# Part of a score-maximum stage and a projection moved to other slots of a software-pipelined attention and expert kernel

## The chip, the cores and the metric

The kernel runs on one core of a Trainium2 chip. The metric is the device time of one execution in microseconds (us), here the median of three runs of the kernel before: 494.87 us (494.33 to 495.47).

## What is computed

Sixteen sequences of 256 tokens with 128 features go through causal attention with 16 heads of 8 features, a layer norm, a residual and a second norm, then through a mixture of 14 experts of which each token uses two, and a last norm. Cut to what matters here:

```python
qkv = target @ w_qkv                                  # per batch: 256 x 128 by 128 x 384
scores = einsum('bhqd,bhkd->bhqk', q, k) / sqrt(8)    # causal
attn = softmax(scores)
x = proj(attn @ v) + resid                            # layer norm; + x; layer norm
logits = x @ gate_w.T                                 # 14 experts, the best two of each token
out = w0 * expert0(x) + w1 * expert1(x)               # gelu MLP of 256 features
x = layernorm(x + clip(x + out))
```

## The kernel before

The attention part is a pipeline written out by hand. The loop runs over t from 0 to 21; body t works on several batches at once, and each body has eight slots, u = 0 to 7. Every engine walks through the same slots and has its own program order; semaphores tie them together. In body t:

- Batch t is read in: its tokens are turned (`turn_x`, L1580) into G, ScalarE copies them (L884), `project` (L1588) makes queries and keys in G, and these float32 values are split into three bf16 parts: the high part by ScalarE (L890), the rest by VectorE (`split`, L1059), the middle part by ScalarE (L899), the low part by GpSimd (L799). The SP queue sends every part to its place in `q_stack` and `k_stack`, where the scores are later one bf16 matmul with 64 rows.
- Batch t - 2 gets its row maxima: six units (`M_UNITS`). TensorE fills 1024 columns of PSUM with scores (L1536, masks L1542) and VectorE reduces them (L1227). The tiles `M_both` and `S[1]` take turns. At u = 7 the maxima are turned (L1641), ScalarE negates them (L936, L947), and SP sends them into the stack.
- Batch t - 3 (at u = 2 to 7, pairs 0 to 5) and batch t - 4 (at u = 0 and 1, pairs 6 and 7) get their scores (L1498, masks L1506) in the single tile `S[0]`, and ScalarE the exponentials (L879), one for each pair of heads; GpSimd cuts off the diagonal of pairs 3 to 6 (L765). TensorE multiplies by the values (L1561) at u = 2, 3, 5 and 7.
- Batch t - 4 is normalised (L1236, L1242), turned and projected; y is made at the end of the body (L1352).
- Batch t - 5 has its first norm (L1252, L1272, L1294, L1305), second norm (L1314, L1319, then four small operations of GpSimd up to L758, then ScalarE's L923), and its gate (L1340 to L1345).
- Batch t - 6: the places of its rows are counted (the rank matmuls L1679 to L1684, row numbers L1259), and GpSimd scatters them with four indirect DMAs (L792), at u = 2 to 5.

From body 19 on, the tiles of the experts follow. The steps that matter below are the maxima and their reductions, turn_x and project, split, the three splits' places on ScalarE and GpSimd, and what stands beside them in each slot.

## Time and profile before

| | us |
|---|---|
| median of 3 runs | 494.87 |
| lowest, highest | 494.33, 495.47 |
| profiled execution | 491.78 |
| its span | 490.0 |
| busy in the span: TensorE, VectorE | 370.4 (76%), 322.0 (66%) |
| busy: GpSimd, ScalarE | 290.2 (59%), 260.4 (53%) |

All rows below are of the one profiled execution. Times count from the start of its span. PE is TensorE (PEld its weight loads), DVE VectorE, ACT ScalarE, POOL GpSimd, SP SyncE with its DMA queue. "remote" as a releaser means that the trace doesn't tell which instruction ended the wait.

### The profile page before, as it was taken

How to read it: one execution, taken by the hardware profiler on the slowest of the kernel's cores; microseconds unless marked ns; L12 is line 12 of the kernel's file. 1: busy time of each engine (PE TensorE's matmuls, PEld its weight loads, DVE VectorE, ACT ScalarE, POOL GpSimd, SP SyncE). 2: the span in 40 equal slices, each digit the busy share in tenths (PEclk: the TensorE clock that was granted, in tenths of full speed). 3: DMA queues.
4: the chain of work that ended last, by engine and by line, in shares of the span. 5: the costliest groups of instructions: out<-in, count | busy, mean ns of one | idle time of the engine just before them, and what ended most of it. 6: DMA issues, size and time to landing. Idle time of an engine off the chain costs nothing. (4 is left out here: it accounts for less than half of the span.)

```text
span 490.0 us, 12841 instructions
## 1 busy us (share of the span) xinstructions
PE 370.4 (76%) x4145; PEld 270.7 (55%) x4145; DVE 322.0 (66%) x1056; ACT 260.4 (53%) x624; POOL 290.2 (59%) x455
## 2 busy tenths in 40 slices
PE   5678998778788789788886887676677677879770
PEld 3455555445455455555544446565566567766670
DVE  6965777876686586677769635633546666762396
ACT  2146676557557556657765466342436444453054
POOL 7513468668667757767756156767465555656171
PEclk9779999999999899889989578876789988889895
DMA  5433433433333333243302311222322223220663
GB/s 132 114 80 85 108 106 96 119 101 87 101 102 95 87 108 96 79 119 85 102 24 60 47 51 43 67 65 72 119 82 68 65 67 79 75 79 8 202 208 107
DMA packets 72974, 44.02 MB, mean 90 GB/s; under 512 B 13233, under 2 KB 68931, under 8 KB 72796
## 3 DMA queue, kind: packets, MB, share of 16 engines
q1 hardware_dynamic: 66650, 33.11, 25.7%
q0 software_dynamic: 4640, 9.36, 5.9%
q10 hardware_dynamic: 1618, 0.73, 0.6%
q8 instruction: 34, 0.56, 0.5%
q14 instruction: 32, 0.26, 0.2%
HBM read 18.54 MB, written 12.36 MB: 63 GB/s over the span
## 5 line engine op out<-in xcount | busy, mean ns | idle before, releaser
L879 ACT ACTIVATE probs<-S 128x768 f32<-128x768 f32 x128 | 104.1, 813 | 74.9 <-remote 32.3
L746 POOL DMA_INDIRECT results<-tile_rows x77 | 77.3, 1004 | 57.0 <-DVE tile_rows L1098 36.8
L792 POOL DMA_INDIRECT sorted_rows<-x,row_no x64 | 65.6, 1025 | 32.8 <-DVE row_no L1259 18.8
L1498 PE MATMUL S<-q_stack,k_stack 64*128 64x256 bf16 (+1 forms) x512 | 45.5, 258 | 30.6 <-ACT probs L879 30.0
L1227 DVE TENSOR_REDUCE row_max<-S 128x4 f32<-128x1024 f32 (+1 forms) x48 | 58.5, 1219 | 13.1 <-remote 7.1
L1227 DVE TENSOR_REDUCE row_max<-M 128x4 f32<-128x1024 f32 (+1 forms) x48 | 58.3, 1214 | 11.1 <-PE M L1542 11.0
L1561 PE MATMUL O<-probs,flat 128*32 128x256 f32 (+1 forms) x1024 | 59.3, 352 | 1.7 <-DVE row_chosen L1276 1.7
L765 POOL TENSOR_SCALAR_AFFINE_SELECT probs<-probs 128x256 f32<-128x256 f32 x104 | 40.0, 410 | 13.2 <-ACT probs L879 12.9
L799 POOL TENSOR_TENSOR flat<-rest,flat 128x512 bf16<-128x512 f32 x16 | 18.5, 1158 | 46.6 <-ACT flat L899 26.9
L1498 PEld LDWEIGHTS S<-q_stack,k_stack 64*128 64x128 bf16 x512 | 17.3, 97 | 51.6 <-ACT probs L879 43.9
L1561 PEld LDWEIGHTS O<-probs,flat 128*32 128x32 f32 x1024 | 28.0, 114 | 25.5 <-issue 10.5
L869 ACT ACTIVATE hT<-S,q_stack 128x128 f32<-128x128 f32 x78 | 25.3, 373 | 20.9 <-PE S L1607 11.7
L1340 DVE MAX8 top_v_all<-M 128x8 f32<-128x14 f32 x32 | 4.2, 171 | 45.2 <-PE M L1647 39.3
L869 ACT ACTIVATE hT<-S,k_stack 128x128 f32<-128x128 f32 x76 | 24.7, 372 | 15.1 <-PE S L1607 7.5
L1607 PE MATMUL S<-rows_t,k_stack 128*128 128x128 f32 x152 | 29.6, 329 | 2.6 <-issue 1.8
L1607 PE MATMUL S<-rows_t,q_stack 128*128 128x128 f32 x156 | 27.0, 301 | 0.9 <-issue 0.7
L1607 PEld LDWEIGHTS S<-rows_t,k_stack 128*128 128x128 f32 x152 | 25.8, 240 | 3.1 <-issue 3.1
L1089 DVE COPY q_stack<-experts 128x642 f32 x39 | 22.1, 570 | 7.4 <-issue 3.9
L1614 PE MATMUL M<-k_stack,hT 128*128 128x128 f32 x132 | 22.9, 300 | 4.2 <-DVE tile_rows L1098 2.8
L1089 DVE COPY k_stack<-experts 128x642 f32 x38 | 22.3, 589 | 4.1 <-DVE tile_rows L1098 2.7
L1614 PE MATMUL M<-q_stack,hT 128*128 128x128 f32 x116 | 21.8, 319 | 4.2 <-DVE tile_rows L1098 4.1
L1607 PEld LDWEIGHTS S<-rows_t,q_stack 128*128 128x128 f32 x156 | 23.1, 213 | 1.8 <-issue 1.7
(271 smaller groups left out, 911.2 us busy)
## 6 DMA issues: line engine op xcount, KB each, us to landing
q_stack<-flat SPq DMA_DIRECT2D x96, 64.0 KB
k_stack<-flat SPq DMA_DIRECT2D x85, 64.0 KB
tile_rows<-sorted_rows SPq DMA_DIRECT2D x77, 64.5 KB
experts<-in_L_ffn_w_dram SPq DMA_DIRECT2D x28, 128.0 KB
xin<-in_L_attn_target_dram SPq DMA_DIRECT2D x16, 128.0 KB
xres<-in_L_attn_target_dram SPq DMA_DIRECT2D x16, 128.0 KB
out_dram<-probs SPq DMA_DIRECT2D x8, 256.0 KB, 2.3
q_stack<-results SPq DMA_DIRECT2D x7, 256.0 KB, 3.1
```

Of the source, the lines that this page charges most:

```text
L746: pool.indirect_dma_start(results, bass.IndirectOffsetOnAxis(ap=y_rows[:, slot, D:ROW].bitcast(U32), axis=0), y_rows[:, slot, 0:D], None, ...
L765: last = pool.affine_select(out=diag, in_=diag, compare_op=ALU.is_ge, fill=0.0, base=0, pattern=[[0, 2], [1, P]], channel_multiplier=-1)
L792: pool.indirect_dma_start(sorted_rows, bass.IndirectOffsetOnAxis(ap=row_no[:, q * 2 * TT + n:q * 2 * TT + n + 1], axis=0), x2[:, q, n % 2, ...
L799: pool.tensor_tensor(part_l[:, r], rest[:, :, :], part_m[:, r], ALU.subtract).then_inc(l_split, 1)
L869: act.activation(hT[:, (s - 2) % HR, f], hidden_of(s - 2, f), ACT.Gelu, bias=expert_now[(s - 2) % XR][:, AT_B1 + f:AT_B1 + f + 1]).then_in ...
L879: act.activation(probs[:, n].rearrange("p (a q) -> p a q", a=2), S[0][:, :].rearrange("p (a q) -> p a q", a=2)[:, :, 0:T + P], ACT.Exp, sc ...
L1089: dve.tensor_copy(expert_now[q], experts[:, bass.ds(e * SIZE, SIZE)]).then_inc(expert_ready, 1)
L1227: dve.tensor_reduce(row_max[:, (r - 2) % R, :, g0:g0 + ng, half], maxima_of[i % 2][:, :].rearrange("p (a h k) -> p a h k", a=2, h=ng), X, ...
L1498: last = pe.matmul(S[0][:, 512 * a + at:512 * a + at + nq], k_stack[rows, b, n, half * P:half * P + P], q_stack[rows, b, n, T - nq:T], sta ...
L1561: last = pe.matmul(O[32 * j:32 * j + 32, T - nq:T], v_flat[:, at:at + 32], probs[:, h // 2, (h % 2) * (T + P) + of:(h % 2) * (T + P) + of ...
L1607: pe.matmul(hidden_of(s - 2, f), expert_now[(s - 2) % XR][:, f * P:f * P + P], rows_t[:, (s - 2) % HR], start=True, stop=True).then_inc(h_ ...
L1614: last = pe.matmul(second(s - 4), hT[:, (s - 4) % HR, f], expert_now[(s - 4) % XR][:, AT_W2 + f * D:AT_W2 + f * D + D], start=(f == 0), st ...
```

## The change

The six maxima units of a batch no longer stand all in body s + 2. Units 0 and 1 move to the last slots (u = 6 and 7) of the body in front; units 2, 3, 4 and 5 stand at u = 0, 1, 2 and 4; none at 3 and 5. Units 0, 1, 3 and 5 use `S[1]`, units 2 and 4 `M_both`. VectorE's reductions move with them: units 0 and 1 behind the second head normalisation of the body in front, ahead of the gate. x's turn moves from u = 1 to 0, its copy from 1 to 0, the projection from u = 2 to 1 (and ahead of the rank matmuls), the high part from 2 to 1, the middle and the low part from 3 to 2, and VectorE's split stands ahead of the reduction of unit 4 instead of behind ys. `m_free` says which earlier reduction must be done before TensorE may write a unit's tile. The core of the diff:

```diff
-        maxima_of = (M_both, S[1])
+        maxima_of = (S[1], S[1], M_both, S[1], M_both, S[1])
...
+        def m_unit(t, u):
+            if u >= 6:
+                return t - 1, u - 6
+            return (t - 2, {0: 2, 1: 3, 2: 4, 4: 5}[u]) if u in (0, 1, 2, 4) else (-1, 0)
+        def m_free(s, i):
+            return NM * s + (0, 1, -1, 2, 3, 4)[i]
...  GpSimd
-                    if u == (0 if early(t) else 3) and on(t):
+                    if u == (0 if early(t) else 2) and on(t):
...  ScalarE: copy of x, high part, middle part
-                    if u == 1 and on(t) and t > 2:
+                    if u == 0 and on(t) and t > 2:
...
-                    if u == (0 if early(t) else 2) and on(t):
+                    if u == (0 if early(t) else 1) and on(t):
...
-                    if u == (0 if early(t) else 3) and on(t):
+                    if u == (0 if early(t) else 2) and on(t):
...  VectorE, in the order of its body
-                reduce(0)
+                reduce(t - 2, 2)
...
-                reduce(1)
+                reduce(t - 2, 3)
...
+                if on(t) and not early(t):
+                    split(t, r)
                 steps(t, 2)
-                reduce(2)
+                reduce(t - 2, 4)
...
-                if on(t) and not early(t):
-                    split(t, r)
-                reduce(3)
...
-                reduce(4)
...
-                reduce(5)
+                reduce(t - 2, 5)
...
                 steps(t, 5)
+                reduce(t - 1, 0)
                 steps(t, 6)
+                reduce(t - 1, 1)
...  TensorE
-                after(pe, m_reduced, NM * (t - 2) + i - 1)
-                to = maxima_of[i % 2]
+                after(pe, m_reduced, m_free(s, i))
+                to = maxima_of[i]
...
-                    if 0 < u < NM and on(t - 2):
-                        maxima(t, r, u)
+                    m, i = m_unit(t, u)
+                    if u > 0 and on(m):
+                        maxima(m, i)
...
-                    if u == 2 and on(t) and t > 2:
+                    if u == 1 and on(t) and t > 2:
                         project(t, r)
...
-                    if u == 1 and on(t) and t > 2:
+                    if u == 0 and on(m):
+                        maxima(m, i)
+                    if u == 0 and on(t) and t > 2:
                         turn_x(t, r, lap)
-                    if u == 0 and on(t - 2):
-                        maxima(t, r, u)
...
-                            pe.wait_ge(m_reduced, NM * (t - 1))
+                            pe.wait_ge(m_reduced, NM * (t - 2) + 5)
```

## Rows read from the trace of the kernel before

**Rows 1.** Grouped waits, 87 to 227 us: who waited for whom, total, times, longest
```profile
ACT probs L879 <- remote: 26.0, 8, 3.4
...
DVE top_v_all L1340 <- PE M L1647: 23.2, 8, 3.3
```

**Rows 2.** Timeline of ScalarE, body 14: start, us, operation [idle before, releaser]
```profile
207.25 0.82 ACT L879 ACTIVATE probs<-S 128x768 f32<-128x768 f32 x1
208.61 0.81 ACT L879 ACTIVATE probs<-S 128x768 f32<-128x768 f32 x1 [0.55 <-PE S L1506]
...
209.97 0.81 ACT L879 ACTIVATE probs<-S 128x768 f32<-128x768 f32 x1 [0.28 <-PE S L1506]
211.03 0.59 ACT L890 CAST flat<-G 128x512 bf16<-128x512 f32 x1 [0.24 <-PE G L1588]
214.95 0.81 ACT L879 ACTIVATE probs<-S 128x768 f32<-128x768 f32 x1 [3.34 <-remote]
215.66 0.61 ACT L899 CAST flat<-rest 128x512 bf16<-128x512 f32 x1
...
219.41 0.81 ACT L879 ACTIVATE probs<-S 128x768 f32<-128x768 f32 x1 [0.86 <-PE S L1498]
220.12 0.87 ACT L923 ACTIVATE x<-ys,centre,rstd 128x128 f32<-128x128 f32 x2
...
222.12 0.81 ACT L879 ACTIVATE probs<-S 128x768 f32<-128x768 f32 x1
...
224.79 0.82 ACT L879 ACTIVATE probs<-S 128x768 f32<-128x768 f32 x1
```

**Rows 3.** Timeline of TensorE, body 14: the projection, the end of maxima unit 3
```profile
209.86 1.13 PE L1588 MATMUL G<-flat,wqk 128*128 128x256 f32 x4
...
211.94 0.28 PE L1542 MATMUL S<-ident_fold,mask_m 64*128 64x128 bf16 x4
```

**Rows 4.** Timeline of VectorE, body 14
```profile
210.71 0.21 DVE L1259 TENSOR_REDUCE row_no<-row_chosen 128x4 uint32<-128x56 f32 x1
...
212.48 0.69 DVE L1059 TENSOR_TENSOR rest<-G,flat 128x512 f32<-128x512 f32 x1
214.15 1.23 DVE L1227 TENSOR_REDUCE row_max<-S 128x4 f32<-128x1024 f32 x1 [0.98 <-remote]
...
219.15 1.23 DVE L1227 TENSOR_REDUCE row_max<-S 128x8 f32<-128x1024 f32 x1 [1.24 <-PE S L1542]
...
220.57 0.29 DVE L1242 TENSOR_TENSOR heads<-G,inv_sum 128x128 f32<-128x128 f32 x1
223.00 0.26 DVE L1340 MAX8 top_v_all<-M 128x8 f32<-128x14 f32 x2 [2.14 <-PE M L1647]
```

**Rows 5.** Timeline of GpSimd, body 14
```profile
211.73 1.09 POOL L792 DMA_INDIRECT sorted_rows<-x,row_no  x1 [1.56 <-DVE row_no L1259]
213.13 0.96 POOL L792 DMA_INDIRECT sorted_rows<-x,row_no  x1 [0.30 <-issue]
...
216.41 1.16 POOL L799 TENSOR_TENSOR flat<-rest,flat 128x512 bf16<-128x512 f32 x1 [2.33 <-DMA q_stack<-flat]
...
218.95 0.20 POOL L758 TENSOR_TENSOR centre<-neg_mean,rstd 128x2 f32<-128x2 f32 x1
219.31 1.07 POOL L792 DMA_INDIRECT sorted_rows<-x,row_no  x1 [0.17 <-issue]
```

**Rows 6.** Timeline of ScalarE, body 5: the exponential of pair 1
```profile
59.87 0.81 ACT L879 ACTIVATE probs<-S 128x768 f32<-128x768 f32 x1 [0.92 <-PE S L1506]
```

**Rows 7.** Timelines of GpSimd and ScalarE, body 10: a single scatter
```profile
148.78 1.07 POOL L792 DMA_INDIRECT sorted_rows<-x,row_no  x1 [0.17 <-issue]
...
150.30 0.81 ACT L879 ACTIVATE probs<-S 128x768 f32<-128x768 f32 x1 [0.78 <-PE S L1498]
```

**Rows 8.** Timeline of bodies 1 and 2: batch 2's projection, a memset of VectorE
```profile
14.24 1.97 PE L1588 MATMUL G<-flat,wqk 128*128 128x256 f32 x4 [0.87 <-DVE flat L1213]
...
15.68 0.91 DVE L1217 MEMSET q_stack<- 128x1024 uint32 x1 [0.16 <-issue]
```

More of the change, by code:

```diff
@@ L1217, in body, with reduce @@
                     dve.memset(zeroed(q_stack[:, 3]), 0).then_inc(queries_zeroed[3], 1)
-                def reduce(i):
-                    if not on(t - 2):
+                def reduce(s, i):
+                    if not on(s):
                         return
                     half, g0, ng = M_UNITS[i]
-                    dve.wait_ge(m_ready, NM * (t - 2) + i + 1)
+                    dve.wait_ge(m_ready, NM * s + i + 1)
                     if i == 0:
-                        after(dve, shift_turned, t - 5)
-                    dve.tensor_reduce(row_max[:, (r - 2) % R, :, g0:g0 + ng, half],
-                                      maxima_of[i % 2][:, :].rearrange("p (a h k) -> p a h k", a=2, h=ng), X, ALU.max).then_inc(m_reduced, 1)
+                        after(dve, shift_turned, s - R + 1)
+                    dve.tensor_reduce(row_max[:, s % R, :, g0:g0 + ng, half],
+                                      maxima_of[i][:, :].rearrange("p (a h k) -> p a h k", a=2, h=ng), X, ALU.max).then_inc(m_reduced, 1)
                 def turned_heads(i):
@@ L1508, in scores, with maxima @@
                 last.then_inc(s_ready, 1)
-            def maxima(t, r, i):
+            def maxima(s, i):
                 half, g0, ng = M_UNITS[i]
                 keys = P * (half + 1)
-                b = (r - 2) % R
+                b = s % R
                 if i == 0:
-                    if t == 2:
+                    if s == 0:
                         pe.wait_ge(folded, 4)
                         pe.wait_ge(consts_v, 2)
-                    pe.wait_ge(stacked[b], stack_count(t - 2))
-                    if on(t - 6):
-                        pe.wait_ge(chosen_done, t - 5)
-                    if on(t - 3):
-                        pe.wait_ge(shift_copied, 2 * (t - 2))
-                if t == 2 and i == 1:
-                    pe.wait_ge(rest_left, 2)
-                after(pe, m_reduced, NM * (t - 2) + i - 1)
-                to = maxima_of[i % 2]
+                        pe.wait_ge(rest_left, 2)
+                    pe.wait_ge(stacked[b], stack_count(s))
+                if i == 2:
+                    if on(s - 4):
+                        pe.wait_ge(chosen_done, s - 3)
+                    if on(s - 1):
+                        pe.wait_ge(shift_copied, 2 * s)
+                after(pe, m_reduced, m_free(s, i))
+                to = maxima_of[i]
                 for j in range(ng):
```

## The prediction

> **What bounds the kernel now.** I read in this order: the page's busy shares (no engine is over 76% busy, so the attention part is a loop of waits), the waits grouped over eight equal bodies, then the timeline of one body, engine by engine. The window from 87 to 227 us holds eight bodies of 17.5 us each. In it ScalarE idles 26.0 us in eight pieces ahead of an exponential, released by something the trace calls remote, and VectorE idles 23.2 us in eight pieces ahead of the gate's maximum [rows 1]. Both are the places that the change touches.
>
> I take the body of t = 14 (batch 14 is projected, batch 12 gets its maxima, batch 11 its scores). Its score tile S[0] is single, so the eight exponentials are a chain: exponential 0.81 us, then scores, then the next. At its fastest a link is 1.36 us, 0.81 and 0.55 of waiting for the masked scores. From pair 6 of one batch to pair 6 of the next the chain takes 224.79 - 207.25 = 17.54 us, against 8 x 1.36 = 10.9 if nothing else held it [rows 2]. The largest hole is 211.62 to 214.95: the exponential of pair 1 starts 3.34 us after ScalarE came free [rows 2].
>
> Who causes that hole is the heart of the matter. The trace shows the matmuls of maxima unit 3 as over by 212.22 [rows 3], but VectorE, which waits for just this unit, starts at 214.15 after 0.98 us idle [rows 4]. So the completion came some 1.9 us after the end that the trace models. In that stretch GpSimd runs two indirect DMAs back to back, 211.73 to 212.82 and 213.13 to 214.09 [rows 5]. In the body of t = 5, where no rows are scattered yet, the same exponential waits only 0.92 us [rows 6]. I read it so: **completions of matmuls come late while the pair of scatters is being issued**, and the chain pays about 2.3 us (3.34 less 0.92, rounded). A single scatter does it too, but for a shorter time: one issued at 148.78 goes with an exponential at 150.30, 0.78 us late [rows 7].
>
> The Trainium skill (Perfetto Trace Analysis, Tensor Engine Instruction) says that the profiler's end of a matmul is computed, and that the semaphore moves only when PSUM has acknowledged the writes. The trace agrees: 212.22 against 214.15. If one believed the computed end instead, the hole would be ScalarE's own, and reordering TensorE or GpSimd would give nothing.
>
> **The change, part by part.** Times are on the clock of the body above; the profiled execution took 491.78 us, the median of the runs shown is 494.87, so a difference found here is taken off the median.
>
> (a) x's turn at u = 0, its copy behind exponential 6, the projection at u = 1. Nothing is added; the copy (0.37) fits ahead of exponential 7, between 208.07 and 208.61 [rows 2]. The projection takes 1.13 us [rows 3] and starts at about 208.5, when the scores of pair 7 are out, so its result is there at 209.65 and ScalarE's high part (0.59) at 210.2 instead of 211.62 [rows 2]. What is queued behind it on TensorE: the rank matmuls (about 0.3, an estimate from their places between rows), unit 4 of the maxima (0.3 to 0.6) and the scores of pair 0. Exponential 0 thus starts at 210.4 rather than 209.97: **0.45 lost**. The rank comes 1.05 us later, and with it the row numbers: 211.76 instead of 210.71 [rows 4], and the first scatter at 212.8 instead of 211.73 [rows 5].
>
> (b) split ahead of unit 4's reduction. VectorE does it straight after the row numbers: 211.97 to 212.65; it ended at 213.17 before [rows 4]. ScalarE's middle part now stands ahead of exponential 1, not behind it, so **ScalarE waits for VectorE here**, with exponential 1 queued behind: 211.2 to 212.65, then 0.61 for the copy [rows 2], exponential 1 at 213.3. Before it was 214.95: 1.65 gained. The scores of pair 1 were done before the first scatter started (about 211.7 against 212.8), so the late completions don't reach them. No maxima unit stands at u = 3 any more either.
>
> (c) GpSimd's low part between scatters 0 and 1. It takes 1.16 us and used to sit behind both, at 216.41 [rows 5]. Now the pair is pulled apart: scatter 0 212.8 to 213.9, low part to 215.05, scatter 1 to 216.3. Then four small operations, which took from 217.57 to 219.15, so about 1.5 [rows 5]: the centre is there at 217.8. The SP queue gets its last four issues (the low part's DMAs) some 2.5 us sooner; nothing waits for these within the body, since the batch's first maxima unit comes at u = 6 of the next.
>
> (d) Exponentials 2 to 4. Pair 2: 213.3 + 0.81 + 0.45 = 214.55; pair 3: + 0.81 + 0.45 = 215.8 (219.41 before). Then x2's two activations (0.87 [rows 2]) wait for the centre at 217.8, so exponential 4 starts at 218.7. This is a new wait: GpSimd, not TensorE, is late last here.
>
> (e) Two reductions moved to u = 6 and 7. All six still cost 1.23 each. VectorE's first half loses one reduction ahead of the heads' normalisation, its end gains two where it now idles (2.14 us before the gate's maximum, 220.86 to 223.00 [rows 4]). But both units use S[1]. TensorE may write unit 0 only after unit 5 was reduced, unit 1 only after unit 0 was, and the scores of pair 5 are queued behind unit 1. VectorE's own walk: unit 4 212.65 to 213.9, ys and its statistics to 215.3 (1.4, an estimate: between the reductions of units 3 and 4 its statistics take 0.7, and ys stands next to the split with 0.6), first normalisation, unit 5 to 216.9, second normalisation (0.54 [rows 4]) to 217.4, unit 0 to 218.65. That is before exponential 4 ends at 219.5, so here it costs nothing: the cover is (d)'s wait for GpSimd. Exponential 5: 220.3 (two copies of 0.4 on ScalarE between). From 5 to the next pair 6 it took 224.79 - 222.12 = 2.67 [rows 2], which I keep: 222.97. The body is then 222.97 - 207.25 = 15.7, which is **1.8 us shorter**.
>
> (f) Late completions of the scatters that now stand alone. No row shows a lone scatter at these places. Bounds: 0 (the four links above all have 0.3 us or more of cover), and 0.78 for each of the two that meet a score tile, so 1.6. The nearest row is the lone one [rows 7], and the waits in (b) and (d) cover most of it: I take 0.2. Gain per body 1.6, between 0.2 and 1.8.
>
> (g) The fill. In body 1 TensorE now has unit 0, then unit 1 behind unit 0's reduction, ahead of batch 2's projection, which stood at 14.24. VectorE is free for unit 0 only after a memset that ends at 16.6 [rows 8], so unit 1 comes at 17.9 and the projection at about 18.5. Some of it returns, as two reductions are done. From 0 to 3 us lost; I take 1.5.
>
> Sum: 8 bodies x 1.6 = 12.8; the bodies of t = 6 and 15 half of it, 1.6; those of t = 3 to 5, 16 and 17 nothing (no scatter, or no projection to part the pair; between -1 and +2 together); fill -1.5. In all **12.9 us off, 482.0**.
>
> The Trainium skill (SBUF — State Buffer, A bandwidth-pool intuition that's wrong) speaks against (e): a DMA whose descriptors GpSimd writes is locked out while VectorE runs an operation in a two-port mode. The case here, told by rows, is rival D below; by the page it would be real if these reductions were such operations.
>
> **The rivals.**
>
> A. The stall goes altogether and GpSimd is not late: a body of 14.9 to 15.2 us (exponential 4 at once after 216.6 and the two copies). For it: 0.8 of (d) is a wait for small operations. Against it: GpSimd's queue, which at 15 us a body is busy nearly all of the time. It gives 9 x 2.4 = 21 off, about 472.
>
> B. The stall travels with the scatter. The first scatter still blocks completions for about 3 us after its start, whatever stands between it and the second, so the scores of pair 2 are out at 215.6, not 214.5, and those of pair 3 are met by the second: 1.5 us lost per body of the 1.8 gained, and the fill costs 1.5. It gives 491 to 496. For it: the lone scatter of rows 7 also delays. Against it: it does so by 0.78 only.
>
> C. **Slower:** the hand-over of S[1] at u = 6 and 7 becomes the limit. If exponentials 2 to 4 keep their times, VectorE ends the normalisation at 220.86 as now [rows 4], reduces unit 0 until 222.1, TensorE follows with unit 1 and the scores of pair 5 at about 222.95 instead of 222.1, and unit 1's reduction ends at 224.0, 1 us after the gate's maximum starts now; y, and the next body's statistics, follow it. So +0.85 to 1.0 per body over 13 bodies, +12, and with the fill 507. It decides when VectorE's second normalisation ends later than 1.2 us before exponential 4 does. For it: in body 14 they stand so, the normalisation ends at 220.86 and exponential 5 starts at 222.12 [rows 2, 4]. Against it: it needs the whole first half to give nothing.
>
> D. Scatters 2 and 3 are held up by the reductions that now run beside them, each to the reduction's end: 2 x 1.23 us on GpSimd, which (d) makes the last in the chain, 2.5 a body and 20 in all, 502. Against it: the scatter at 219.31 took 1.07 us, no longer than that at 211.73, beside a reduction that ran from 219.15 to 220.38 [rows 4, 5].
>
> **How the numbers follow.** The forecast with its own range, 475 to 488: 0.55. A, 465 to 475: 0.15. B, 488 to 497: 0.15. C, 497 to 510: 0.13. D: 0.02. The range takes the forecast, most of A and all of B: 469 to 497, some 0.83. Runs of this kernel spread by 0.23%, so 0.2% is about what can be told from no change. Faster than 493.9: 0.55 + 0.15 + 0.09 of B = 0.79; within 0.2%: 0.04; slower: 0.17.
>
> **What would show it.** The remote waits ahead of pair 1's exponential are gone, and ScalarE idles about 1.4 us ahead of the middle part, released by VectorE's split: (b). GpSimd's low part stands between two scatters, and x2 waits for the centre: (c), (d). VectorE's idle time ahead of the gate's maximum is below 1 us: (e). A wait of over 0.5 us of the scores of pair 5 on a reduction shows C, and a late start of pair 2's or 3's exponential with its matmuls long over shows B. A body above 17 us makes the prediction wrong.

## The result and the profile after

The changed kernel is slower: 502.69 us, median of 26 executions (494.51 to 514.79), against 494.41 (489.90 to 500.27) for the kernel before on the same chip. The ratio is 1.011, 95% interval 1.008 to 1.0141. Ratios here leave out executions more than 1.5% above the fastest of their kernel, which drops 20 of the 29 on record for the changed kernel, while medians are over all, so that the quotient of the two medians is larger, 1.017. The forecast was 482.0 with a range of 469 to 497: the sign was wrong and the time lies outside the range.

The profiled execution took 511.09 us, 8 above the median; two more profiles, of 505.87 and 503.27 us, come in experiments 1 and 4. The page of the changed kernel, span and busy times:

```profile
span 509.3 us, 12845 instructions
PE 379.7 (75%) x4145; PEld 274.2 (54%) x4145; DVE 338.6 (66%) x1056; ACT 264.0 (52%) x624; POOL 290.7 (57%) x455
```

VectorE is busy 338.6 us, 16.6 more than before, though it has the same operations. Of these, 14.1 come from one instruction, ys, before and after (busy time and mean ns behind the count; experiment 5 shows why):

```profile
L1305 DVE SCALAR_TENSOR_TENSOR ys<-yg,rstd,x_beta 128x128 f32<-128x128 f32 x32 | 9.8, 347 | 0.5 <-POOL rstd L784 0.5
```

```profile
L1318 DVE SCALAR_TENSOR_TENSOR ys<-yg,rstd,x_beta 128x128 f32<-128x128 f32 x32 | 23.9, 786 | 0.5 <-POOL rstd L795 0.5
```

The waits of 87 to 227 us, grouped (who waited for whom, total, times, longest), of VectorE and of ScalarE:

```profile
DVE top_v_all L1351 <- PE M L1658: 1.3, 2, 0.6
```

```profile
ACT x L934 <- POOL centre L769: 11.2, 7, 1.7
ACT probs L890 <- PE S L1509: 10.3, 13, 1.4
ACT flat L910 <- DVE rest L1070: 9.6, 8, 1.2
```

Both waits of [rows 1] are gone: no remote wait is left ahead of an exponential, and the gate's maximum waits 1.3 us where it waited 23.2. In their place stand the two waits that the prediction announced, for VectorE's split and for GpSimd's centre, and between them a third, of exponentials for their scores. One body at full clock answers to [rows 2]; ScalarE:

```profile
165.02 0.82 ACT L890 ACTIVATE probs<-S 128x768 f32<-128x768 f32 x1
...
168.39 0.81 ACT L890 ACTIVATE probs<-S 128x768 f32<-128x768 f32 x1 [0.22 <-PE S L1517]
170.40 0.62 ACT L910 CAST flat<-rest 128x512 bf16<-128x512 f32 x1 [1.20 <-DVE rest L1070]
170.92 0.80 ACT L890 ACTIVATE probs<-S 128x768 f32<-128x768 f32 x1
...
173.52 0.81 ACT L890 ACTIVATE probs<-S 128x768 f32<-128x768 f32 x1
175.93 0.88 ACT L934 ACTIVATE x<-ys,centre,rstd 128x128 f32<-128x128 f32 x2 [1.60 <-POOL centre L769]
177.42 0.81 ACT L890 ACTIVATE probs<-S 128x768 f32<-128x768 f32 x1 [0.60 <-PE S L1509]
...
181.34 0.82 ACT L890 ACTIVATE probs<-S 128x768 f32<-128x768 f32 x1
```

This body takes 181.34 - 165.02 = 16.32 us against 17.54. The old hole is closed; a new one, 3.90 us from exponential 3 to exponential 4, has opened. Not every body is like this one. The granted clock by stretches (length, busy time of each engine with its instructions, then the clock as a share of 2.4 GHz, DMA share, GB/s):

```profile
101.77:115.42 13.65, 13.09 (x110) 7.97 (x111) 7.71 (x21) 6.05 (x14) 8.47 (x19) 0.50 0.30 83
115.42:129.07 13.65, 9.82 (x148) 6.31 (x147) 10.44 (x21) 8.40 (x15) 9.04 (x15) 1.00 0.32 88
190.50:204.17 13.67, 13.06 (x110) 7.93 (x111) 7.77 (x23) 6.16 (x15) 8.54 (x19) 0.50 0.29 80
```

For two stretches of 13.7 us TensorE runs at 1.2 GHz, does 110 matmul records instead of 148, and is then itself the limit: the two bodies that each stretch lies in take 21.5 and 18.8, and 21.2 and 18.8 us. In the kernel before, no stretch at 1.2 GHz between 87 and 227 us is longer than 3.4 us. What TensorE did around the fall of the clock at 101.77:

```profile
100.40 0.34 PE L1509 MATMUL S<-q_stack,k_stack 64*128 64x256 bf16 x4
102.33 0.69 PE L1579 MATMUL G<-ident,heads_t 128*128 128x128 f32 x2 [1.59 <-DVE heads L1253]
102.95 1.51 PE L1571 MATMUL O<-probs,flat 128*32 128x256 f32 x16
```

It was idle for 1.59 us in the new hole, from 100.74 to 102.33, and the clock fell inside this time; so it did at 190.50, in an idle time from 189.80 to 191.11. From then on each of its steps takes longer (the same 16 matmuls of L1571 take 0.86 us in bodies at full clock). The fill, TensorE in bodies 1 to 3 ([rows 8] before):

```profile
18.10 2.08 PE L1598 MATMUL G<-flat,wqk 128*128 128x256 f32 x4
...
26.54 0.61 PE L1546 MATMUL S<-k_stack,q_stack 64*128 64x256 bf16 x4 [0.77 <-DVE row_max L1238]
...
28.69 0.61 PE L1546 MATMUL S<-k_stack,q_stack 64*128 64x256 bf16 x4 [1.32 <-DVE row_max L1238]
...
29.44 0.64 PE L1652 MATMUL M<-ident,row_max 128*32 128x128 f32 x4
...
34.22 2.08 PE L1598 MATMUL G<-flat,wqk 128*128 128x256 f32 x4
```

The row turn of batch 0 (L1652) comes at 29.44 instead of 24.64, since units 0 and 1 of batch 1 now stand ahead of it, each waiting for a reduction. In the kernel before:

```profile
24.64 0.64 PE L1641 MATMUL M<-ident,row_max 128*32 128x128 f32 x4 [1.32 <-DVE row_max L1227]
```

Batch 3's projection is then ahead of the first scores at the low clock, and the first exponential starts at 37.36 instead of 30.88.

The sum for this execution, over exponential starts: fill +6.5; batches 0 to 3 +1.7; batches 4 to 12 +7.0 (162.66 against 155.64); 13 to 15 +3.1; the rest +1.0. Together 19.3, which is 509.3 - 490.0.

### The profile page after: what moved, and what is told of

Same layout as the page of the kernel before. It is cut to its first block and busy times, and to the rows that moved or that the text cites. A ratio compares the mean times of both kernels' runs of the same rounds, so it can differ in the third digit from the quotient of the medians.

```text
span 509.3 us, 12845 instructions
## 1 busy us (share of the span) xinstructions
PE 379.7 (75%) x4145; PEld 274.2 (54%) x4145; DVE 338.6 (66%) x1056; ACT 264.0 (52%) x624; POOL 290.7 (57%) x455
## 5 line engine op out<-in xcount | busy, mean ns | idle before, releaser
L1238 DVE TENSOR_REDUCE row_max<-S 128x4 f32<-128x1024 f32 x64 | 78.0, 1218 | 27.3 <-PE S L1552 25.4
L1571 PE MATMUL O<-probs,flat 128*32 128x256 f32 (+1 forms) x1024 | 63.2, 371 | 2.2 <-DVE row_chosen L1287 2.2
L1238 DVE TENSOR_REDUCE row_max<-M 128x8 f32<-128x1024 f32 (+1 forms) x32 | 39.0, 1219 | 17.5 <-PE M L1552 17.5
L1571 PEld LDWEIGHTS O<-probs,flat 128*32 128x32 f32 x1024 | 29.0, 119 | 25.0 <-issue 9.1
L1546 PE MATMUL S<-k_stack,q_stack 64*128 64x256 bf16 (+1 forms) x320 | 29.0, 281 | 14.3 <-DVE row_max L1238 12.0
L810 POOL TENSOR_TENSOR flat<-rest,flat 128x512 bf16<-128x512 f32 x16 | 18.7, 1168 | 27.8 <-ACT flat L910 27.5
L1617 PE MATMUL S<-rows_t,k_stack 128*128 128x128 f32 x152 | 25.6, 294 | 8.8 <-ACT hT L880 3.1
L1624 PE MATMUL M<-k_stack,hT 128*128 128x128 f32 x132 | 24.1, 312 | 10.2 <-DVE tile_rows L1109 9.4
L1617 PE MATMUL S<-rows_t,q_stack 128*128 128x128 f32 x156 | 28.8, 316 | 2.5 <-ACT rows_t L874 2.5
L1617 PEld LDWEIGHTS S<-rows_t,k_stack 128*128 128x128 f32 x152 | 21.7, 206 | 10.2 <-issue 10.2
L1624 PEld LDWEIGHTS M<-k_stack,hT 128*128 128x128 f32 x132 | 20.0, 218 | 12.8 <-issue 12.4
L1617 PEld LDWEIGHTS S<-rows_t,q_stack 128*128 128x128 f32 x156 | 25.1, 230 | 2.8 <-issue 2.7
L1579 PE MATMUL G<-ident,heads_t 128*128 128x128 f32 x64 | 15.2, 322 | 14.7 <-DVE heads L1253 13.5
```

What stands on the lines that cost most here:

```text
L1238: dve.tensor_reduce(row_max[:, s % R, :, g0:g0 + ng, half], maxima_of[i][:, :].rearrange("p (a h k) -> p a h k", a=2, h=ng), X, ALU.max).t ...
L1546: pe.matmul(to[:, 512 * a + j * keys:512 * a + j * keys + keys], q_stack[rows, b, g0 + j, half * P:half * P + P], k_stack[rows, b, g0 + j, ...
L1571: last = pe.matmul(O[32 * j:32 * j + 32, T - nq:T], v_flat[:, at:at + 32], probs[:, h // 2, (h % 2) * (T + P) + of:(h % 2) * (T + P) + of ...
L1617: pe.matmul(hidden_of(s - 2, f), expert_now[(s - 2) % XR][:, f * P:f * P + P], rows_t[:, (s - 2) % HR], start=True, stop=True).then_inc(h_ ...
L1624: last = pe.matmul(second(s - 4), hT[:, (s - 4) % HR, f], expert_now[(s - 4) % XR][:, AT_W2 + f * D:AT_W2 + f * D + D], start=(f == 0), st ...
```

## The experiments

Theory 1, after the result: the loss is in the fill, in the new hole ahead of exponential 4, and in the low clock that TensorE gets when it is idle there. Theory 2 (rival C): the hand-over of `S[1]` is the limit. Later rivals are in the expectations.

All kernels below ran beside the kernel before on their own chip. "First" is the start of the first exponential, "4 to 12" the time from the first exponential of batch 4 to that of batch 13, both in the profiled execution.

| kernel | ratio, interval | median / before | first | 4 to 12 |
|---|---|---|---|---|
| before | 1 | 494.41 | 30.88 | 155.6 |
| the change | 1.011, 1.008 to 1.014 | 502.69 / 494.41 | 37.36 | 162.7 |
| the change, again | 1.0135, 1.008 to 1.019 | 502.04 / 493.68 | 36.60 | 157.9 |
| the change, third | 1.0127, 1.007 to 1.019 | 501.48 / 494.78 | 36.51 | 158.9 |
| projection part alone | 1.0361, 1.030 to 1.043 | 516.83 / 493.68 | 32.68 | 169.4 |
| maxima part alone | 0.9978, 0.995 to 1.001 | 492.66 / 493.68 | 35.68 | 147.2 |
| change, old fill | 1.0154, 1.012 to 1.019 | 501.53 / 493.68 | 34.48 | 160.0 |
| maxima part, old fill | 0.9925, 0.989 to 0.996 | 486.46 / 490.76 | 33.04 | 146.3 |
| change + extra matmuls | 1.0152, 1.009 to 1.021 | 496.82 / 490.76 | 36.87 | 148.4 |
| the same, again | 1.0049, 1.001 to 1.009 | 497.46 / 494.78 | 37.27 | 149.0 |
| the same, old fill | 1.0028, 0.999 to 1.007 | 497.70 / 494.96 | 34.08 | 151.0 |
| change, low part late | 1.0053, 1.001 to 1.009 | 495.76 / 490.76 | 36.67 | 152.3 |
| change, scatters moved | 1.0054, 1.002 to 1.009 | 499.72 / 494.78 | 36.62 | 157.4 |
| change, ys sooner | 0.9929, 0.989 to 0.997 | 492.49 / 495.33 | 37.17 | 147.5 |
| change, both | 0.9748, 0.970 to 0.980 | 481.68 / 494.96 | 36.79 | 141.6 |
| change, both, old fill | 0.9674, 0.961 to 0.974 | 479.72 / 494.96 | 35.16 | 145.3 |
| projection part, both | 0.9753, 0.970 to 0.980 | 482.45 / 495.33 | 33.95 | 145.3 |
| before, low part between | 0.9952, 0.991 to 1.000 | 490.85 / 490.76 | 31.11 | 155.0 |
| before, scatters moved | 0.9720, 0.967 to 0.977 | 481.60 / 494.78 | 30.63 | 148.2 |
| maxima part, old fill, scatters moved | 0.9656, 0.961 to 0.970 | 477.38 / 494.96 | 33.19 | 138.4 |

**1. The changed kernel once more.** Is the low clock a matter of one execution?

> The changed kernel once more, unaltered, for a second profile. Theory 1 (fill and a new hole): the first exponential starts at 37.4 us again, bodies at full clock take 16.1 to 16.6 us, and only bodies under TensorE's lower clock take 18 to 21.5; which bodies these are differs from profile to profile, so the span may be anywhere from 493 to 510. Theory 2 (the hand-over of S[1] is the limit): the long bodies stand at the same place in every profile, with TensorE waiting for a reduction in them, whatever the clock.

Two bodies of 21.2 us, but other ones than in the first profile (batches 8 and 10; there 4 and 9). The third profile, of experiment 4, has bodies of 20.5, 20.3 and 18.7. So the long stretches come in every profile, and where they fall varies.

**2. The two halves.** One kernel takes the projection, the copy, the three splits' places and VectorE's split from the change and leaves the maxima; the other the reverse.

> The kernel before with x's turn, projection, splits and VectorE's split moved one slot sooner, and the maxima where they were. Theory 1: the first exponential comes at 31 us as before; the wait ahead of pair 1's exponential shrinks from 3.3 us to about 1.2 us; ys stretches beside GpSimd's low part, and x2 waits 1 to 2 us for the centre; bodies of 16 to 17 us, in all 484 to 493 us. Theory 2: with no hand-over the whole gain appears, bodies of 15.7 us, 480 us.

> The kernel before with the six maxima units moved as in the change, and x's turn, projection and splits where they were. Theory 1: first exponential at 35 to 37 us; bodies 17.3 to 18 us, ys at its old 0.6 us; 499 to 504 us. Theory 2: the hand-over adds 0.85 to 1 us to each of 13 bodies, 18.4 us each, and 507 us or more in all.

Missed by 24 to 37 us for the first, and the surprise of the study: the projection part alone is the harmful one (1.036), the maxima part, with the hand-over in it, loses nothing (492.66, at least 6 us below both forecasts). The hand-over of `S[1]` (theory 2, rival C of the prediction) is thereby out as the main cause. (For the maxima part, 0.998 cannot be told from no change: batches 4 to 12 gain 8.4 us, and the fill, the first and the last batches take them back.) The projection part alone, TensorE:

```profile
177.65 0.40 PE L1536 MATMUL S<-k_stack,q_stack 64*128 64x128 bf16 x8 [1.34 <-DVE row_max L1227]
...
180.02 0.44 PE L1569 MATMUL G<-ident,heads_t 128*128 128x128 f32 x2 [1.59 <-DVE heads L1242]
```

TensorE waits twice for VectorE in a body, and stretches of 10.2 us at 1.2 GHz follow (83, 141 and 216 us). What makes VectorE late is experiment 5's matter.

**3. The fill.** Batches 0 and 1 keep all six maxima units in body s + 2, in the old order, for the changed kernel and for the maxima part:

```diff
             if u >= 6:
-                return t - 1, u - 6
+                return (t - 1, u - 6) if t > 2 else (-1, 0)
```

> The changed kernel, but batches 0 and 1 keep all six maxima units in body s + 2; from batch 2 on they stand as in the change. Theory 1: the first exponential starts at 31 to 33 us instead of 37.4 and the median is 4 to 6 us below that of the changed kernel, about 497. Theory 2: the fill makes up for itself later, less than 1.5 us of difference.

> The kernel before with the maxima moved as in the change, but with the projection and its splits where they were, and with all maxima of the first two batches still in their old body, so that the pipeline fills as before. Moving the maxima alone gave 0.9978 of the time before with a first exp at 35.68 (30.88 before). Theory 1 (the maxima move gains 0.7 us a body and pays 4.8 in the fill): the first exp comes at 31 to 34, bodies stay at 16.0 to 16.5, and the time is 487 to 491, ratio 0.985 to 0.995. Theory 3 (what the fill loses is made up later anyway, or the low clock decides): the first exp comes sooner, but bodies grow to 16.7 or more, and the time stays 491 to 495, ratio 0.995 to 1.00.

The first exponential comes 2 to 3 us sooner, not 6; the units of batches 0 and 1 are thus less than half of what the fill lost. The projection part alone starts 1.8 us later than the kernel before (32.68), and the rest is not traced. In the changed kernel the time doesn't follow (501.53), in the other it falls from 0.9978 to 0.9925: the bodies decide.

**4. Work for the idle TensorE.** Maxima unit 4 is computed twice more into M at u = 5, in the hole (`busy` issues its matmuls; 0.8 us in the trace, where the expectations say 1.1); nobody reads it:

```diff
+                    if u == 5 and on(t - 2):
+                        pe.wait_ge(m_reduced, NM * (t - 2) + 5)
+                        for _ in range(2):
+                            busy(t - 2)
```

> The changed kernel with idle-time work for TensorE only: after the scores of unit 3, where the trace of the changed kernel shows TensorE 1.25 us idle (173.48 to 174.73) while ScalarE waits for GpSimd's centre, it computes maxima unit 4 of the same batch twice more into M, whose reduction is done by then (170.28 to 171.5); about 1.1 us of matmuls in each body, which nobody reads. The result is unchanged. Theory 1 (the long stretches of 1.2 GHz come from TensorE's idleness at this place): the 13.6 us stretches go, every body from 4 to 12 takes 16.0 to 16.7 us, and the time is 488 to 496, ratio 0.99 to 1.00. Theory 3 (the low clock has nothing to do with this hole, or the time of the slow bodies is not due to the clock): two or more bodies of 18 to 22 us stay, and the time is 500 to 506; the extra matmuls may add up to 13 bodies x 0.5 us where the turn of the heads waits for them.

> The changed kernel with the extra matmuls for TensorE in its idle time, and the fill as before: a second look at what the extra matmuls do. With them the profiled execution had no long stretch at 1.2 GHz from 94 to 250 us and ended at 489.2, but the median was 496.8. Theory 1 (the long stretches are gone in every execution; what is left over the profiled one is the fill and the tail): no body over 18 us from 4 to 12, mean granted clock of the core 0.90 or more, and the time is 486 to 494. Theory 3 (the long stretches come and go by chance, and the one profile was a lucky one): at least one body over 18 us, and the time is 494 to 501.

> The changed kernel with the extra matmuls where TensorE is idle, once more, beside the changed kernel on the same chip. Theory 1 (its idleness there brings the long stretches of 1.2 GHz, which cost about 10 us in bodies 4 to 12): 5 to 12 us below the changed kernel, no stretch over 7 us at 1.2 GHz from body 4 to 12, and the core's mean granted clock above 0.89 where the changed kernel has 0.87. Theory 3 (the low clock costs nothing that other waits don't hide): within 2 us of the changed kernel.

> The changed kernel as it is, for the comparison with the one before it. Both theories: 499 to 506, ratio 1.01 to 1.02, one or two bodies of 18 to 22 us between 4 and 12.

The clock by stretches of 50 us, the kernel with the extra matmuls:

```profile
95.00:145.00 50.00, 42.08 (x657) 28.10 (x656) 41.75 (x105) 33.60 (x67) 36.61 (x65) 1.00 0.37 100
145.00:195.00 50.00, 43.57 (x679) 29.47 (x679) 41.82 (x108) 35.20 (x68) 37.70 (x68) 1.00 0.40 107
195.00:245.00 50.00, 41.65 (x662) 27.67 (x658) 42.79 (x110) 33.15 (x65) 36.39 (x66) 1.00 0.37 99
```

and the changed kernel on the same chip:

```profile
95.00:145.00 50.00, 40.79 (x559) 26.15 (x559) 39.32 (x97) 31.36 (x60) 33.54 (x59) 0.90 0.36 96
145.00:195.00 50.00, 40.70 (x604) 26.19 (x604) 40.56 (x101) 33.43 (x64) 36.80 (x67) 0.97 0.38 103
195.00:245.00 50.00, 40.84 (x557) 26.31 (x556) 38.39 (x102) 31.36 (x61) 31.81 (x58) 0.90 0.33 89
```

More work for TensorE, and batches 4 to 12 take 149.0 instead of 158.9 us. In the profiles theory 1 is right: with the hole filled the long stretches are gone, and with them some 10 us. The medians say less: 497.46 against 501.48, 4.0 us, between the forecasts of the two theories; on the first chip (496.82 against 490.76 for the kernel before, ratio 1.0152) nothing was to be seen; and with the old fill the 497.70 and one body of 18.9 us fit theory 3's numbers. Two of the three profiled executions were the fastest of their kernel. What the clock does in the slower executions of these kernels, no profile shows. The results give only each execution's mean clock: 0.871 in the middle of 29 of the changed kernel, 0.891 before, 0.907 with the extra matmuls; and over those 29 the span falls by 3.3 us for each 0.01 of clock (correlation -0.71), over 29 of the kernel before by 1.3. The clock's share of the loss is thus between 4 and 10 us, not settled closer.

**5. The new hole.** Two things could hold x2 up: ys, which takes 1.89 us for its two instructions where it took 0.6, and the second scatter ahead of the centre. The first try puts only GpSimd's low part back behind the second scatter.

> The changed kernel with one thing undone: GpSimd's low part goes back behind the second scatter (it stood ahead of it). Theory 1 (the 1.89 us of VectorE's ys, 0.61 in the kernel before, comes from the low part of GpSimd running beside it, and that, not the split itself, makes x2 wait for the centre): ys takes 0.6 us again or the stretch moves to what VectorE does beside the low part, x2's wait for the centre (1.60 us) shrinks to under 0.8 or goes, the gap from exp 3 to exp 4 falls from 3.9 to about 3, bodies at 2.4 GHz take 15.5 to 16.3 us, and the time is 492 to 500. Theory 2 (the order on GpSimd only moves the wait): the centre is ready no sooner, since the low part is then between the second scatter and the centre, the gap from exp 3 to exp 4 stays 3.7 to 4.5, and the time is 499 to 507.

```diff
-                    if u == (0 if early(t) else 2) and on(t):
+                    if u == (0 if early(t) else 3) and on(t):
```

As forecast, ys takes 0.60, exponential 3 to 4 about 2.5, and the time 495.8. But bodies take 16.1 to 18.5 us, not 15.5 to 16.3: the two scatters are a pair again, and exponential 1 to 2 takes 2.5 to 2.8 instead of 1.35. That part of the hole only moved. The 495.8 also flatters: on this chip the kernel before takes 490.76, and the ratio is 1.005. Then the four corners of two edits. The scatters' slots, the second one behind the centre:

```diff
-            {2: (0,), 3: (1,), 4: (2,), 5: (3,)}
+            {2: (0,), 4: (1,), 5: (2,), 6: (3,)}
```

and VectorE's ys ahead of the reduction of unit 4:

```diff
                     split(t, r)
-                steps(t, 2)
-                reduce(t - 2, 4)
                 if on(t - 5):
...
                     last.then_inc(ys_done, 1)
+                steps(t, 2)
+                reduce(t - 2, 4)
```

> The changed kernel with the second scatter behind the centre and the later ones one unit on; ys stays behind the reduction of unit 4. With ys moved as well the ratio was 0.9748. Theory 1 (both are needed: ys runs beside the low part, takes 1.9 us and ends at the point from which the centre starts): ys takes 1.9, the centre starts when its statistics are done, some 1.3 us later than in the kernel with both, the gap from exp 3 to exp 4 is 3.0 to 3.5, bodies 15.9 to 16.4, and the time 488 to 495. Theory 5 (the order on GpSimd is all, the longer ys is hidden): the gap is 2.6 to 2.9 as with both, and the time 480 to 486.

> The changed kernel with VectorE's ys right behind the split, ahead of the reduction of maxima unit 4; the scatters as in the change. Theory 1 (either of two things holds x2 back to the same point: the longer ys, and the second scatter ahead of the centre): ys takes 0.6 and its statistics are done by 172.5 in place of 174.2, but GpSimd does the second scatter until then (it ended at 174.16), so that the centre is ready no sooner, the gap from exp 3 to exp 4 stays 3.5 to 4.2, and the time is 496 to 503. Theory 5 (the longer ys alone is what the change lost by): the gap falls under 3, and the time is 480 to 490.

> The changed kernel with two orders changed so that x2 need not wait: VectorE computes ys right behind the split (ahead of the reduction of maxima unit 4, and so ahead of GpSimd's low part), and GpSimd does the centre of the second layer norm ahead of the second scatter, the later scatters one unit on. Theory 1 (the new hole ahead of exp 4 is the x2 wait, made of ys 1.3 us longer and the second scatter's 1.25 us ahead of the centre, and TensorE's idleness in it gives the 1.2 GHz stretches): ys takes 0.6, the centre ends near exp 3's end, the gap from exp 3 to exp 4 falls from 3.9 to about 2.5, bodies take 14.8 to 15.8 us at 2.4 GHz, no stretch of 13.7 us at 1.2 GHz inside bodies 4 to 12, and the time is 482 to 490. Theory 4 (the moved scatters hold TensorE's completions up somewhere else, as the pair did in the kernel before): the gap from exp 3 to exp 4 or the next one stays near 3.5 to 4, bodies take 16.0 to 16.8, and the time is 493 to 503.

> The same, with all maxima of the first two batches in their old body, so that the pipeline fills as in the kernel before. In the changed kernel this brought 0.5 us, in the kernel with only the maxima moved 4 us. Theory 1 (bodies decide, and the fill counts in full once nothing in them slows down): 1.5 to 4 us below the one before it, 479 to 487. Theory 3 (the sooner start is lost again to the clock): within 1 us of it.

> The kernel with the projection part of the change alone (1.036 of the time before), with both orders changed: ys right behind the split, the second scatter behind the centre, the maxima as in the kernel before. Theory 1 (the projection part is harmful through the hole and the low clock that the hole brings, not in itself): ratio 0.97 to 0.985, bodies of 15.3 to 16.2 us. Theory 6 (without the maxima moved, the units of this part meet the scores in the same slots and exp 3 waits for them, 2.94 us from exp 2 to exp 3 in place of 1.25): ratio 0.99 to 1.01, the gap from exp 2 to exp 3 stays over 2.5.

The changed kernel, the instructions of ys in one body (duration in ns, least/median/most):

```profile
L1318 DVE SCALAR_TENSOR_TENSOR ys<-yg,rstd,x_beta x2: 334/980/1627, 171.4 to 173.0; 128x128 f32<-128x128 f32 x2
```

GpSimd beside it:

```profile
171.71 1.18 POOL L810 TENSOR_TENSOR flat<-rest,flat 128x512 bf16<-128x512 f32 x1
...
173.05 1.11 POOL L803 DMA_INDIRECT sorted_rows<-x,row_no  x1 [0.17 <-issue]
...
175.70 0.19 POOL L769 TENSOR_TENSOR centre<-neg_mean,rstd 128x2 f32<-128x2 f32 x1
176.07 1.07 POOL L803 DMA_INDIRECT sorted_rows<-x,row_no  x1 [0.17 <-issue]
```

and with both orders changed:

```profile
L1316 DVE SCALAR_TENSOR_TENSOR ys<-yg,rstd,x_beta x4: 339/342/346, 160.2 to 175.5; 128x128 f32<-128x128 f32 x4
```

One of the two instructions takes 0.33 us, the other 1.63. The low part runs from 171.71 to 172.89; the second instruction of ys, due at 171.75, ends some 0.4 after that. In eight of the nine bodies of batches 4 to 12 ys ends 0.4 to 0.5 us after the low part, in the ninth 0.2. So the instruction does not seem to run slowly; it stands still until GpSimd is through and then takes about its usual time. The Trainium skill (SBUF — State Buffer, Who interferes with whom) says that a VectorE instruction with two inputs in SBUF contends with a GpSimd instruction that reads SBUF, since the second input comes through the port pair that the two engines share, and that this pair is an exclusive lock. The trace agrees; away from the low part each instruction of ys takes 0.34.

What it costs shows on TensorE. The heads' normalisation stands behind ys on VectorE, so TensorE waits for it, issues the scores of exponential 4 late, and these meet the third scatter. The changed kernel, and then ys sooner:

```profile
174.73 0.44 PE L1579 MATMUL G<-ident,heads_t 128*128 128x128 f32 x2 [1.25 <-DVE heads L1253]
...
176.28 0.34 PE L1509 MATMUL S<-q_stack,k_stack 64*128 64x256 bf16 x4
```

```profile
164.32 0.44 PE L1579 MATMUL G<-ident,heads_t 128*128 128x128 f32 x2
...
165.81 0.33 PE L1509 MATMUL S<-q_stack,k_stack 64*128 64x256 bf16 x4
```

In the first these scores end at 176.62, in the scatter of 176.07 to 177.14, and the exponential starts only at 177.42. In the second they end at 166.14, ahead of the scatter at 166.94, and exponential 4 follows x2 at once. x2 waits for the centre as long as in the changed kernel (1.57 and 1.60), as theory 1 said, but the gap from exponential 3 is 3.16, and the time 492.49 lies between the two forecasts. This one order turns the loss into a gain, from 1.011 to 1.0135 down to 0.993. The scatters' order alone brings little (gap 3.9 to 4.6 and 499.72 us, both more than theory 1 had), since the centre then waits for the later statistics. Both together: gap 2.6 to 2.9, no long stretch at 1.2 GHz in batches 4 to 12, ratio 0.9748. The projection part with both orders is at 0.9753 too, from 1.0361: it was harmful through what stood behind it, not in itself (theory 1; its bodies take 16.0 to 16.6, a little over the forecast).

**6. The aim of the change, by other means.** The kernel before with only the low part between the first two scatters (its lines stand ahead of slot 3's scatter instead of behind it); the kernel before with only the scatters' line of experiment 5; and that line on the best kernel so far:

> The kernel before with GpSimd's low part moved between the first two scatters, nothing else. Theory 1 (two scatters back to back are what holds TensorE's completions up by 1.5 to 3 us): the wait of 3.34 us ahead of exp 1 falls to about 1.5, the gap from exp 0 to exp 1 from 4.9 to 3.3 to 4, and the time is 480 to 490, ratio 0.97 to 0.99, unless the low part, which waits for the split of the middle part, moves the second scatter and what hangs on it. Theory 2 (a lone scatter holds them up as well, or the wait is for the split): the low part waits for ScalarE's middle part, which comes behind exp 1, so that the second scatter starts 2 us later and with it the centre and x2; the time is 494 to 502, ratio 1.00 to 1.015.

> The kernel before with the second scatter behind the centre and the later ones one unit on, nothing else: the pair back to back is taken apart without moving the projection or the maxima. With only the low part put between the two the ratio was 0.9952, since exp 3 then waited for the second scatter. Theory 1 (the pair is what makes exp 1 wait to the scatter's end, and the second scatter behind the centre holds nothing up): the gap from exp 0 to exp 1 falls from 4.9 to about 3.3, no new gap, bodies 15.7 to 16.3 instead of 17.2 to 17.8, and the time is 477 to 485, ratio 0.965 to 0.98; the change's aim is then reached by this line alone. Theory 4 (another scatter holds up another exp): bodies 16.5 or more, and the ratio 0.985 to 1.0.

> The best kernel so far (only the maxima moved, fill as before; 0.9925 of the time before) with the second scatter behind the centre, and the third and fourth one unit on, so that the first two are no longer back to back. Theory 1 (a pair back to back holds TensorE's completions up until 0.6 us after its end, a lone scatter only for its own 1.1 us): exp 2 no longer waits for a late completion, the gap from exp 1 to exp 2 falls from 2.8 to about 1.6, bodies take 15.0 to 15.6, and the time is 474 to 481, ratio 0.97 to 0.98. Theory 4 (each scatter holds up what comes in it wherever it stands, so that a moved one costs what it saved): bodies stay at 15.8 to 16.3 and the time within 3 us of the kernel without this, ratio 0.987 to 0.998.

The first, TensorE, GpSimd and ScalarE:

```profile
113.04 0.33 PE L1498 MATMUL S<-q_stack,k_stack 64*128 64x256 bf16 x4
```

```profile
108.45 1.09 POOL L798 DMA_INDIRECT sorted_rows<-x,row_no  x1 [1.13 <-DVE row_no L1259]
...
112.91 0.98 POOL L798 DMA_INDIRECT sorted_rows<-x,row_no  x1 [0.16 <-issue]
```

```profile
110.12 0.81 ACT L879 ACTIVATE probs<-S 128x768 f32<-128x768 f32 x1 [1.79 <-PE S L1506]
...
114.49 0.81 ACT L879 ACTIVATE probs<-S 128x768 f32<-128x768 f32 x1 [1.42 <-PE S L1498]
```

Exponential 1 waits 1.79 instead of 3.34, but exponential 3 now waits for scores that ended at 113.37, inside the second scatter. Each exponential starts 0.6 us after its scatter's end. The stall is split in two and travels, as theory 2 said. The ratio is 0.995, and the medians are equal (490.85 and 490.76).

With only the scatters' line changed, the ratio is 0.972: one line, and 481.6 us. Its GpSimd and ScalarE:

```profile
146.94 1.07 POOL L792 DMA_INDIRECT sorted_rows<-x,row_no  x1 [0.17 <-issue]
```

```profile
142.27 0.81 ACT L879 ACTIVATE probs<-S 128x768 f32<-128x768 f32 x1 [1.80 <-PE S L1506]
...
148.30 0.81 ACT L879 ACTIVATE probs<-S 128x768 f32<-128x768 f32 x1 [0.61 <-PE S L1498]
```

The second scatter is now the one at 146.94, just behind the centre, where the third stood before. It still holds exponential 4 up, as the third did in most bodies of the kernel before (waits of 0.57 to 0.92); exponential 1 waits 1.80, for the first scatter alone, instead of 3.34. So nothing new is held up, and the pair is gone. Bodies take 15.9 to 16.5 us, but 16.9 to 17.4 where a stretch of 3.4 us at 1.2 GHz falls into one (98, 115, 132 and 214 us). With the maxima part the ratio is 0.9656, the fastest kernel of the study: bodies of 15.4 us, and no stretch at 1.2 GHz from 34 to 238 us. Both times lie in theory 1's ranges.

Beside this line the change itself adds nothing. With its own scatters moved too it reaches 0.9748, and its projection part 0.9753, where the kernel before with that line is at 0.9720. Only the maxima part with the old fill may add to it (0.9656; the intervals, 0.961 to 0.970 and 0.967 to 0.977, overlap).

## Why the prediction was wrong

Three terms of the sum failed. In (e), 1.4 us for ys and its statistics: they took 2.8. In (g), 1.5 us for the fill: it took 6.5, and 5.6 to 5.7 in the other two profiles. And TensorE's clock, which has no term at all and was so put at nothing without a reason. The steps in order:

- **What bounds the kernel** (the pair of scatters holds completions up) was right, and is now shown: moving the second scatter behind the centre, with the third and fourth one slot on and nothing else, takes 1.4 to 1.9 us out of the gap from exponential 0 to 1 and 2.8% off the time.
- **(a), (b), (c)** were right to 0.3 us. From exponential 6, exponential 1 was to come at +6.05 and came at +5.90; 2 and 3 at +7.30 and +8.55, and came at +7.26 and +8.50. Exponential 0 lost 0.65, not 0.45.
- **(d)** was right in kind: x2 waits for the centre. It was mis-sized. The centre came at +10.87 instead of +10.55, and exponential 4 at +12.40 instead of +11.45. Of these 0.95 us 0.3 are the centre and 0.6 the wait for scores behind x2, see (f).
- **(e)** held for the moved reductions. Those at u = 6 and 7 wait little, and TensorE waits for one for 0.44 us in the body shown. Rival C, which rested on this, did not come about; D neither, the third and fourth scatter take 1.07 and 0.97 us. But its walk of VectorE took 0.6 for ys from ys's own row of before; it did not ask what would run beside it once (c) had put the low part there. From the start of ys to the end of its statistics VectorE took 2.8 us (171.41 to 174.20), not 1.4, and the heads' normalisation stands behind it.
- **(f)** took 0.2 for late completions. It was 0.6, at the third scatter, because ys had pushed the scores of pair 4 into it. This is rival B on a small scale.
- So a body at full clock took 16.32, not 15.7: 1.2 us gained, not 1.8 (1.6 in the sum).
- **(g)** was mis-sized: 6.5 us and not 1.5, with the end of the range at 3. Batch 2's projection came at 18.10, as forecast (18.5). Left out was body 2, where two units of batch 1 stand ahead of batch 0's row turn; by experiment 3 that is 2 to 3 us, and the projection part some 1.8. TensorE also runs at 1.2 GHz here from 16 us to about 37; what this adds was not measured. Batch 3 then lost 2.0 more (17.73 against 15.72), where the sum had a gain of 0.8 for this body.
- **No step asked for TensorE's clock.** Nine bodies at 16.32 would be 146.9 us, 8.7 less than before; they took 157.9 to 162.7 in three profiles. The start lost 8.2 to 8.5 us up to batch 4 in all three. So an estimate from these sums, with all nine bodies at 16.32, leaves the three executions 0.5 us shorter to 3.5 us longer than the profiled one of the kernel before: the start alone used up what the bodies gained, and the low clock made the loss. Experiment 4 puts the clock at 4 (medians) to 10 us (profiles). Much of both the hole and the low clock comes from ys beside the low part: with ys sooner, and nothing else, the ratio is 0.993 and the longest stretch at 1.2 GHz in batches 4 to 12 is 6.8 us. The prediction summed idle time on the chain and never looked at what TensorE, idle in the new hole, would be granted. The "body above 17 us" that it named as its refutation came twice and more in every profile.
- That the kernel before with the scatters' line changed is at 481.6, next to the forecast of 482.0, is a coincidence of two kernels. What it bears out is the size in (b): 1.65 us off the gap to exponential 1.
- Three smaller sums of the prediction are off, and nothing hung on them: 3.34 less 0.92 is 2.4, not 2.3; 21 us off 494.87 (rival A) give 474, not 472; rival C's 12 us give 507 without the fill and 508.4 with it.

## What to carry to other kernels

When an operation is moved, ask what it will now run beside, and take its duration from a row with that neighbour; the same instruction took 0.33 and 1.63 us. Where a change trades a wait that TensorE fills with work for one in which it is idle, read the granted clock of the stretches and count what a fall costs. And before moving several steps to get out of the way of a stall, try moving the one operation that makes it: here one line of scatter slots gained 2.8%, and the change as a whole lost 1% and added nothing to that line.

## What the runs showed of the hardware

- Engines that wait for TensorE's matmuls start only 0.2 to 0.8 us after the end of an indirect DMA on GpSimd, though the modelled end of the matmuls lies inside it; a lone one does it too. Read as completions held up, not all are: in the changed kernel exponential 3 starts at 173.52 although a scatter runs from 173.05. By what mechanism, and what decides, no run tells.
- Two VectorE instructions of the same shape took 334 and 1627 ns, the second beside a GpSimd operation of 1.18 us; it ended 0.2 to 0.5 us after that operation in each of nine bodies.
- Giving TensorE 0.8 us more matmuls in each body made nine bodies 10 us shorter in profiled executions (149.0 against 158.9), the medians only 4.0.
